# Layer norms whose aggregation adds epsilon through a third group of statistics

**Profiler page.** The page is one execution under the profiler, slowest core; times in us unless marked ns, Lnnn a source line. Parts: engine busy times, 40 slices in busy tenths (PEclk is TensorE's granted clock), DMA queues, the critical chain, the costliest instruction groups (busy, mean ns, idle before and its releaser), DMA issues.

```text
span 147.9 us, 3065 instructions; the slowest of 8 cores (144.7 to 147.9 us)
## 1 busy us (share of the span) xinstructions
PE 139.7 (94%) x872; PEld 114.3 (77%) x872; DVE 127.0 (86%) x367; ACT 107.5 (73%) x197; POOL 110.6 (75%) x215
## 2 busy tenths in 40 slices
PE   7993999999999999999898999999999999999991
PEld 7863776677679997898787776886877778777990
DVE  5206178999999999799999999999999998999981
ACT  3000262946786596699989999999999999998920
POOL 6001999967479974878792998949999999999650
PEclk9998699999999999999999999999999999999999
DMA  2999999980000000000000000112103303338345
GB/s 81 237 93 311 322 317 328 321 338 25 2 0 0 4 2 0 2 4 0 0 0 0 0 7 0 35 38 52 23 0 73 71 0 75 73 71 230 107 131 161
DMA packets 12729, 13.08 MB, mean 88 GB/s; under 512 B 9221, under 2 KB 9919, under 8 KB 12330
## 3 DMA queue, kind: packets, MB, share of 16 engines
q1 hardware_dynamic: 12662, 12.87, 30.7%
q10 hardware_dynamic: 52, 0.03, 0.1%
HBM read 8.75 MB, written 2.05 MB: 73 GB/s over the span
## 4 chain that ended last, share of the span: by engine, by line
PE 67%; DVE 8%; POOL 7%; DMA 6%; ACT 5%; issue 3%; SPq 2%; ACTq 0%; POOLq 0%; DVEq 0%
PE ring L1184 16%; PE ring L1215 10%; PE ring L1337 10%; PE up_ps L1316 8%; PE gate_ps L1316 7%; DMA vec<-in_lns 6%; PE ring L1287 3%; PE ring L1307 3%; PE ring L1269 3%; PE ring L1187 3%; PE ring L1196 2%; POOL rows L511 2%; POOL rows L516 2%; DVE rows L958 2%; PE ring L1207 2%
## 5 line engine op out<-in xcount | busy, mean ns | idle before, releaser
L1184 PE MATMUL ring<-conv_sb,xT 128*125 128x256 f32 x128 | 32.9, 402 | 0.4 <-DMA xT<-in_x_turned 0.2
L1184 PEld LDWEIGHTS ring<-conv_sb,xT 128*125 128x125 f32 x128 | 23.9, 197 | 5.1 <-DMA xT<-in_x_turned 0.5
L1088 DVE TENSOR_TENSOR u<-u,up_ps 125x1024 f32<-125x1024 f32 x16 | 19.4, 1214 | 0.5 <-PE up_ps L1316 0.4
L1093 DVE TENSOR_REDUCE u_max<-u 125x1 f32<-125x1024 f32 x16 | 19.2, 1207 | 0.0
L491 POOL TENSOR_TENSOR rstd<-var_eps,neg_half 125x2 f32<-125x2 f32 x24 | 18.6, 779 | 0.8
L735 ACT ACTIVATE u<-gate_ps,step_gate 125x1024 f32<-125x1024 f32 x16 | 18.0, 1124 | 0.5 <-PE gate_ps L1316 0.3
L1316 PE MATMUL up_ps<-w_tern,qT 128*125 128x512 bf16 x64 | 16.5, 380 | 0.4 <-DVE qT L1075 0.4
L1316 PE MATMUL gate_ps<-w_tern,qT 128*125 128x512 bf16 x64 | 16.5, 380 | 0.0
L1337 PE MATMUL ring<-w_tern,uT 128*125 128x256 bf16 x128 | 16.0, 273 | 0.0
L575 POOL TENSOR_SCALAR u<-u,u_scale 125x1024 f32<-125x1024 f32 x14 | 15.8, 1128 | 0.1
L1337 PEld LDWEIGHTS ring<-w_tern,uT 128*125 128x125 bf16 x128 | 14.2, 137 | 1.1
(11 more groups left out here) (150 smaller groups left out, 385.5 us busy)
## 6 DMA issues: line engine op xcount, KB each, us to landing
xT<-in_x_turned SPq DMA_DIRECT2D x7, 500.0 KB, 11.1
out_rows<-rows SPq DMA_DIRECT2D x7, 224.0 KB
w_raw<-in_w_gate SPq DMA_DIRECT2D x1, 1024.0 KB, 12.6
w_raw<-in_w_up SPq DMA_DIRECT2D x1, 1024.0 KB, 14.6
w_raw<-in_w_down SPq DMA_DIRECT2D x1, 1024.0 KB, 18.3
conv_sb<-in_conv_w SPq DMA_DIRECT2D x2, 256.0 KB, 4.0
xT<-in_x_turned SPq DMA_DIRECT2D x2, 250.0 KB, 4.3
vec<-in_lns SPq DMA_DIRECT2D x1, 256.0 KB, 11.2
```

Of the source, the lines that this page charges most:

```text
L1088: dve.tensor_tensor(u[0:T, i % U_BUFS, :], u[0:T, i % U_BUFS, :], up_ps[0:T, :], ALU.mult).then_inc(signal("times_up", i), 1)
L1093: dve.tensor_reduce(u_max[0:T, i:i + 1], u[0:T, i % U_BUFS, :], AX_X, ALU.max, apply_absolute_value=True).then_inc(signal("u_max", i), 1)
L1184: pe.matmul(dst, xT[:, PAIR * p + n, j, :], conv_sb[:, j, :], start=(j == 0), stop=False)
```

**Old kernel.**

| what | value |
|---|---|
| time, median of 3 runs | 150.3 us (149.79 to 150.56) |
| span of the profiled execution, slowest core | 147.9 us (cores 144.7 to 147.9) |
| TensorE busy | 139.7 us, 94% |
| VectorE busy | 127.0 us, 86% |
| GpSimd busy | 110.6 us, 75% |
| ScalarE busy | 107.5 us, 73% |
| TensorE busy from 35 to 60 us | 25.00 us |
| TensorE busy from 100 to 140 us | 40.00 us |
| chain that ended last | TensorE 67%, VectorE 8%, GpSimd 7%, DMA 6%, ScalarE 5% |

**Task.**

```python
fused = layernorm(einsum('btkc,ock->bto', xp, conv_w) + conv_b, g1, b1)   # norm "1"
h = layernorm(gelu(fused + mean(xp, axis=2)), g2, b2)                     # norm "2"
h = h + attention(layernorm(h))                                           # norm "a"
h = h + ffn(layernorm(h))                                                 # norm "3"
# layernorm: (x - mean) / sqrt(var + 1e-5), over C = 256
# attention: softmax(causal(n qk n^T / 16)) n ov
# ffn: bitlinear(silu(bitlinear(n, w_gate)) * bitlinear(n, w_up), w_down), 256 -> 1024 -> 256
# bitlinear: 8-bit activations by row maximum, ternary weights
```

**Change tried.** The tile of statistics has nine values for each sequence instead of six. The last three are written once, at the start: a group of count 0, mean 0 and summed square 256 epsilon. The aggregation reads all three groups, so what it gives as the variance is variance plus epsilon, and `rstd` reads it directly. The steps `var_eps` of norms 1, a and 3 are gone on both engines, as are those of norm 2 except where the variance comes from a sum of squares (pairs 2 and 3). The aggregation also waits for the semaphore of the fills.

```diff
-        eps = sb("eps", [P, PAIR])
...
-        stats = {k: sb(f"stats{k}", [P, NSEQ, 6]) for k in LNS}
+        stats = {k: sb(f"stats{k}", [P, NSEQ, 9]) for k in LNS}
...
-        var_eps = {k: sb(f"var_eps{k}", [P, NSEQ]) for k in LNS}
+        var_eps = sb("var_eps", [P, NSEQ])
...
-            pool.memset(eps[:, :], LN_EPS)
+            for k in LNS:
+                pool.memset(stats[k][:, :, 6:8], 0.0)
+                pool.memset(stats[k][:, :, 8:9], C * LN_EPS)
...
-                pool.wait_ge(*done(f"moments_{k}", p))
-                pool.tensor_tensor(var_eps[k][0:T, pair(p)], mv[k][0:T, pair(p), 1], eps[0:T, :],
-                                   ALU.add).then_inc(signal(f"var_eps_{k}", p), 1)
...
             def rstd_of(k, p):
-                pool.wait_ge(*done(f"var_eps_{k}", p))
-                pool.tensor_tensor(rstd[k][0:T, pair(p)], var_eps[k][0:T, pair(p)], neg_half[0:T, :],
-                                   ALU.pow).then_inc(signal(f"rstd_{k}", p), 1)
+                squares = k == "2" and has("square_2", PAIR * p)
+                pool.wait_ge(*done("var_eps_2" if squares else f"moments_{k}", p))
+                pool.tensor_tensor(rstd[k][0:T, pair(p)], var_eps[0:T, pair(p)] if squares else mv[k][0:T, pair(p), 1],
+                                   neg_half[0:T, :], ALU.pow).then_inc(signal(f"rstd_{k}", p), 1)
...
-                dve.bn_stats(stats[k][0:T, i, :], src).then_inc(signal(f"stats_{k}", i), 1)
+                dve.bn_stats(stats[k][0:T, i, 0:6], src).then_inc(signal(f"stats_{k}", i), 1)
...
             def moments_of(k, p):
                 for sem_count in both_done(f"stats_{k}", p):
                     dve.wait_ge(*sem_count)
+                dve.wait_ge(filled, 1)
                 dve.bn_aggr(mv[k][0:T, PAIR * p, :], stats[k][0:T, PAIR * p, :])
                 dve.bn_aggr(mv[k][0:T, PAIR * p + 1, :], stats[k][0:T, PAIR * p + 1, :]
                             ).then_inc(signal(f"moments_{k}", p), 1)
...
-                        last = dve.tensor_scalar(var_eps[k][0:T, i:i + 1], mv[k][0:T, i, 1:2], LN_EPS, None, ALU.add)
-                last.then_inc(signal(f"var_eps_{k}", p), 1)
```

More of the change, by code:

```diff
@@ L68 @@
     add_skip:6 stats_1:9 shift_a:1 weight_mean:0 add_skip:7 moments_1:4 weight_steps:0 weight_round:1
-    weight_round:0 center_2:3 scale_1:8 stats_1:11 stats_1:10 sum_x:5 shift_a:0 h_shift:2 var_eps_1:4 stats_a:5
+    weight_round:0 center_2:3 scale_1:8 stats_1:11 stats_1:10 sum_x:5 shift_a:0 h_shift:2 stats_a:5
     scale_1:9 moments_1:5 stats_a:4 moments_a:2 scale_1:11 scale_1:10 weight_ternary:1 stats_1:13 add_skip:10
-    add_skip:11 var_eps_a:2 weight_ternary:0 stats_1:12 stats_2:11 add_skip:8 moments_1:6 scale_1:13 shift_a:2
-    scale_1:12 stats_2:10 moments_2:5 var_eps_2:5 add_skip:9 stats_a:6 neg_max:1 stats_2:8 neg_max:0 stats_2:9
+    add_skip:11 weight_ternary:0 stats_1:12 stats_2:11 add_skip:8 moments_1:6 scale_1:13 shift_a:2
+    scale_1:12 stats_2:10 moments_2:5 add_skip:9 stats_a:6 neg_max:1 stats_2:8 neg_max:0 stats_2:9
     moments_2:4 weight_round:2 sum_x:6 weight_ternary:2 stats_a:7 inv_sum:1 stats_1:14 moments_a:3 add_skip:13
     stats_1:15 moments_1:7 inv_sum:0 add_skip:12 shift_a:3 scale_1:15 add_att:0 stats_3:0 add_att:1 scale_1:14
-    sum_x:7 neg_max:2 stats_3:1 moments_3:0 stats_a:10 inv_sum:2 stats_a:11 moments_a:5 var_eps_a:5 shift_2:4
+    sum_x:7 neg_max:2 stats_3:1 moments_3:0 stats_a:10 inv_sum:2 stats_a:11 moments_a:5 shift_2:4
     stats_3:2 stats_3:3 shift_3:0 moments_3:1 norm_3:1 shift_a:5 stats_2:13 copy_v:3 q_max:0 stats_2:12 q_inv:0
     q_steps:0 add_skip:14 add_skip:15 shift_3:1 q_scale:0 add_att:4 moments_2:6 add_att:5 neg_max:3 stats_3:5
-    stats_a:9 stats_a:8 moments_a:4 stats_3:4 moments_3:2 stats_2:14 var_eps_3:2 q_max:1 shift_a:4 stats_2:15
+    stats_a:9 stats_a:8 moments_a:4 stats_3:4 moments_3:2 stats_2:14 q_max:1 shift_a:4 stats_2:15
     copy_v:5 copy_qT:0 q_inv:1 scale_2:13 neg_max:5 scale_2:12 inv_sum:3 h_finish:6 moments_2:7 stats_a:12 q_max:2
@@ L110 @@
 GPSIMD_ORDER = """
[L111 to L120, removed]
+    sum_x:1 rstd_1:0 sum_x:2 attn_lo:0 rstd_1:1 rstd_2:0 sum_x:3     rstd_1:2 attn_lo:1 rstd_2:1 center_2:2 rstd_a:0 rstd_1:3     rstd_a:1 var_eps_2:2 rstd_2:2 shift_2:2 h_scale:2 var_eps_2:3 hT_lo:1 rstd_2:3 rstd_1:5 shift_2:3
@@ new lines @@
+    hT_lo:0 rstd_1:4 rstd_a:2 h_scale:3 h_shift:3 rstd_2:5 rstd_1:6 shift_2:5 hT_lo:2     rstd_a:3 h_scale:5 h_shift:5 add_att:3 rstd_2:4 add_att:2 rstd_3:0     rstd_a:5 rstd_3:1 rstd_1:7 h_scale:4 h_shift:4 q_round:0 q_round:1     rstd_a:4 rstd_2:6 rstd_3:2 shift_3:2 rstd_2:7 q_scale:1 q_round:2 shift_2:7 q_round:3     rstd_a:6 h_scale:7 q_steps:1 q_scale:2 h_shift:7 rstd_3:3 shift_3:3 q_round:5 hT_lo:6 q_steps:2
+    q_round:4 q_scale:3 rstd_a:7 rstd_3:5 shift_a:7 q_round:7 q_round:6 u_round:0
@@ L121 @@
+    shift_3:5 q_steps:3 u_scale:1 hT_lo:7 rstd_3:4 shift_3:4 u_round:1 q_scale:5 q_round:11 u_round:3
     q_steps:4 u_round:2 q_round:10 q_round:9 q_round:8 down_step:0 q_steps:5 q_int:5 down_step:1 down_step:4
-    add_att:12 add_att:13 u_scale:4 u_scale:5 u_round:4 add_att:15 var_eps_3:6 u_round:5 rstd_3:6 add_att:14
-    shift_3:6 u_scale:7 u_round:6 down_step:6 add_ffn:0 var_eps_3:7 rstd_3:7 u_round:7 down_step:7 q_scale:6
+    add_att:12 add_att:13 u_scale:4 u_scale:5 u_round:4 add_att:15 u_round:5 rstd_3:6 add_att:14
@@ L124 @@
+    shift_3:6 u_scale:7 u_round:6 down_step:6 add_ffn:0 rstd_3:7 u_round:7 down_step:7 q_scale:6
     q_round:12 q_round:13 shift_3:7 q_steps:6 down_step:5 u_scale:8 add_ffn:1 u_round:8 u_scale:9 add_ffn:2
@@ L476, in center_2, with var_eps_2 @@
                                    ALU.mult).then_inc(signal("center_2", p), 1)
[L478 to L482, removed]
-                                       ALU.add).then_inc(signal(f"var_eps_{k}", p), 1)
-                    return
-                pool.wait_ge(*done(f"moments_{k}", p))
-                pool.tensor_tensor(var_eps[k][0:T, pair(p)], mv[k][0:T, pair(p), 1], eps[0:T, :],
-                                   ALU.add).then_inc(signal(f"var_eps_{k}", p), 1)
+            def var_eps_2(p):
+                for sem_count in both_done("square_2", p):
+                    pool.wait_ge(*sem_count)
+                pool.tensor_scalar(var_eps[0:T, pair(p)], sq_sum[0:T, pair(p)], 1.0 / C, LN_EPS, ALU.mult,
+                                   ALU.add).then_inc(signal("var_eps_2", p), 1)
             def rstd_of(k, p):
-                pool.wait_ge(*done(f"var_eps_{k}", p))
-                pool.tensor_tensor(rstd[k][0:T, pair(p)], var_eps[k][0:T, pair(p)], neg_half[0:T, :],
-                                   ALU.pow).then_inc(signal(f"rstd_{k}", p), 1)
+                squares = k == "2" and has("square_2", PAIR * p)
+                pool.wait_ge(*done("var_eps_2" if squares else f"moments_{k}", p))
+                pool.tensor_tensor(rstd[k][0:T, pair(p)], var_eps[0:T, pair(p)] if squares else mv[k][0:T, pair(p), 1],
+                                   neg_half[0:T, :], ALU.pow).then_inc(signal(f"rstd_{k}", p), 1)
             def shift_of(k, p):
@@ L593, in _ @@
                      "u_round": u_round, "u_int": u_int, "add_ffn": add_ffn,
[L594 to L597, removed]
+                     "var_eps_2": var_eps_2,
+                     "rstd_1": lambda p: rstd_of("1", p), "rstd_2": lambda p: rstd_of("2", p),
+                     "rstd_a": lambda p: rstd_of("a", p), "rstd_3": lambda p: rstd_of("3", p),
                      "shift_2": lambda p: shift_of("2", p), "shift_a": lambda p: shift_of("a", p),
@@ L1151, in _ @@
                      "stats_3": lambda i: stats_of("3", i), "moments_3": lambda p: moments_of("3", p),
-                     "var_eps_1": lambda p: var_eps_of("1", p), "var_eps_2": lambda p: var_eps_of("2", p),
-                     "var_eps_a": lambda p: var_eps_of("a", p), "var_eps_3": lambda p: var_eps_of("3", p),
                      "shift_2": lambda p: shift_of("2", p), "shift_a": lambda p: shift_of("a", p),
```

**Estimate beforehand.** TensorE was taken to bound the kernel, so only its idle time, 1.22 us, could shrink. Additions on the chain, 0.7 us, less 0.3 us given back, made 0.4 us: 150.3 - 0.4 = 149.9 us, within 149.1 to 150.9 us.

**After the run.** New time over old: 0.9937, so faster.

Over 20 runs of each, the kernel took 149.71 us after the change and 150.47 us before, by the medians. The ratio is 0.9937 with a 95% interval of 0.9909 to 0.9965, or 0.95 us less, between 0.5 and 1.4 us. It counts fast runs alone and so leaves out eight of the 20 after the change, one of 169.99 us (one die at a lower clock) and seven of 150.53 to 151.03 us, a range in which seven of the runs before lie too. It may therefore show a little too much: with only the run of 169.99 us left out, the means are 149.82 and 150.34 us, 0.51 us apart. A second comparison on the chip gave 149.34 us against 150.26 us, a ratio of 0.9953 (0.9918 to 0.9988).

The account below looks back on a forecast made before the run.

Parts of the forecast that it names:

- two sizes that were both too high: Chain between 66 and 92 us: 0.7 us of removed additions, less 0.3 us for VectorE's longer aggregations and added wait.
- likeliest case: Whole kernel: measured time within 0.5% of the time before, chance 0.58.
- what bounds the kernel, and that only TensorE's waits can shrink: Where the change acts, TensorE bounds and does no less work; only its idle time, 1.22 us, can shorten.
- 0.7 us of additions on the chain: Between 66 and 92 us, removed additions on the chain count 0.20, 0.21, 0.16 us and a fourth about as much.
- VectorE's 0.20 us: Chain between 66 and 92 us: VectorE's removed addition counts 0.20 us of the some 0.7 us.
- GpSimd's first term: Chain between 66 and 92 us: a removed GpSimd addition counts 0.21 us of the some 0.7 us.
- The fourth term: Chain between 66 and 92 us: a fourth removed addition, about as much as the 0.20, 0.21 and 0.16 us.
- The third: Chain between 66 and 92 us: a removed GpSimd addition counts 0.16 us of the some 0.7 us.
- 0.3 us given back by the wider aggregation and the added wait: On VectorE, busy 19.4 of 20 us in both stages, these give back 0.3 of the 0.7 us.
- idle time as the measure of what there is to gain: In the two stages where most norms run, TensorE's idle 0.94 + 0.28 = 1.22 us caps the gain.
- The rival way, slower through VectorE: VectorE: 0.05 to 0.1 us a pair adds 1 to 1.5 us, less 0.7: about 151.0 us; slower by over 0.5%: 0.16.

**Why the forecast of a small gain was right, and which terms were off.**

**The main cause.** The change is faster because additions in front of the reciprocal square root left the chain that feeds TensorE, GpSimd's above all. From the last convolution matmul to the last down matmul, TensorE took 86.66 us before and 86.06 us after, on every core within 0.03 us of these means. With all 30 additions back it took 86.71 us and the time was that of the kernel before (ratio 1.000, 0.9961 to 1.0039). With GpSimd's 25 alone back it took 86.60 us, with its 13 later ones alone 86.59 us, and with VectorE's five alone 86.20 us.

That the time came out as forecast is in part luck. The forecast's range, 149.1 to 150.9 us, was wide enough for a gain of 1.2 us or a loss of 0.6 us, and its middle came from two sizes that were both too high and partly cancelled. Its likeliest case, a change within 0.5%, had a chance of 0.58, and a gain of over 0.5% one of 0.26. The measured ratio, 0.9937, lies in the second and the repeated one, 0.9953, in the first, with intervals that reach into both.

**Held: what bounds the kernel, and that only TensorE's waits can shrink.** The forecast said that TensorE bounds the kernel and that the change only lets its data come sooner. Most of the removed work bought nothing. GpSimd's busy time fell by 3.4 us, from 110.6 to 107.2 us, and the kernel by under 1 us. One addition, that of norm 3 for the fourth pair near 87 us, accounts for 0.26 us: put back alone, it delayed its rstd by 0.27 us and lengthened TensorE's part from 86.06 by 0.26 us. Behind it stand a rstd, two shifts, two normalizations, a table load of 1.28 us and the exponentials, with no slack up to TensorE. The Trainium skill's page "ScalarE: Activation LUTs", section "What ACT_TABLE_LOAD costs", gives 1283 ns for the load itself; the trace agrees, with 1.28 us.

**Held in size, not in its make-up: 0.7 us of additions on the chain.** The forecast took 0.20 us of VectorE's and 0.21, 0.16 and about as much of GpSimd's from the chain between 66 and 92 us. Putting all 30 back costs 0.64 us, GpSimd's 25 alone 0.54 us and VectorE's five alone 0.14 us. The shares overlap a little, as their sum of 0.68 us shows. Compared start by start with the changed kernel, as the mean of the eight cores, TensorE falls behind at three places alone, and from the last of them to the end this changes by at most 0.01 us:

| kernel | behind at the up projection near 78 us | behind the transposes near 83 us | at the transposes of the probabilities near 92 us |
|---|---|---|---|
| before | 0.12 us | 0.23 us | 0.60 us |
| all 30 additions back | 0.13 us | 0.24 us | 0.63 us |
| VectorE's five back | 0.13 us | 0.13 us | 0.13 us |
| GpSimd's 25 back | 0.01 us | 0.25 us | 0.54 us |
| GpSimd's later 13 back | 0.01 us | 0.24 us | 0.54 us |
| one back (norm 3, fourth pair) | 0.01 us | 0.01 us | 0.26 us |

So VectorE's 0.20 us was worth 0.12 us. GpSimd's first term, 0.21 us, is at most 0.11 us of the gain: near 83 us TensorE's transposes begin just behind GpSimd's rounding, which stands behind that addition in its list. No run put this addition back alone. The fourth term, about 0.2 us, measured 0.26 us. The third, 0.16 us, has at most the rest, 0.11 of the 0.37 us that TensorE gains between 83 and 92 us. In the changed kernel GpSimd, with that addition out, sits idle for 0.27 us until ScalarE's rows are there (core 6):

```profile
83.96 1.27 POOL L502 TENSOR_TENSOR rows<-rows,vec 125x512 f32<-125x512 f32 x1 [0.27 <-ACT rows L623]
```

**Mis-sized: 0.3 us given back by the wider aggregation and the added wait.** With everything else as before, these two cost 0.05 us. An aggregation went from 176 to 189 ns, and VectorE, busy for 19.4 of 20 us, was not what TensorE waited for at most of these steps. With 0.05 in place of 0.3 us, the forecast's own sum gives 0.65 us, against 0.60 us found from the last convolution matmul on. So this is the term that made the forecast gain of 0.4 us smaller than the measured one (0.5 us by the means of nearly all runs, 0.95 us by the ratio of 0.9937, and 0.7 us in a second comparison). The rest of the distance from 149.9 to 149.71 us is small beside the scatter; the forecast also started from 150.3 us where the kernel before measured 150.47 us.

**Failed: idle time as the measure of what there is to gain.** The forecast took TensorE's idle time from 60 to 100 us, 1.22 us, as the most there was to gain. The gain stayed below it, but idle time does not measure a gain: it fell by only 0.40 us (0.12 and 0.28) while TensorE's starts moved forward by 0.60 us. At the transposes of the probabilities the trace shows 0.28 us of idle time, and without it they began 0.37 us sooner after the step in front of them (0.93 in place of 1.30 us). That step's four matmuls count as busy for 1.03 us in both kernels, so in the changed one the transposes begin 0.10 us before its end. A wait takes this overlap away inside time that counts as busy. The Trainium skill says in "Perfetto Trace Analysis", section "Identifying the Most-Contended Engine", that matmul busy share is not a good measure of how close a kernel is to the roofline, because pipelined instructions look smaller in the trace. The trace agrees that busy time misses a part of what there is to gain, 0.60 us against 0.40 us.

**Left out: the early part.** The forecast looked at nothing ahead of 35 us. On five cores of the execution before, the convolutions waited 0.6 to 1.3 us for the bank that VectorE frees; after the change seven cores waited 0.3 to 0.9 us, and with all additions back five waited 1.2 us. With GpSimd's 12 earlier additions out and the later ones back, it was 0.3 to 1.6 us, so that run doesn't bear the cause out. Nor does the second trace of the changed kernel, where it was 0.4 to 1.3 us on four cores. With all 25 of GpSimd's additions back it was 1.1 to 1.7 us on four, and with VectorE's five alone 0.4 to 0.6 us on five: GpSimd's earlier additions may lengthen this wait, but it scatters too much to show it. The slower cores of the execution before, 1, 5 and 7, had no such wait: they waited 2.4 to 2.8 us for `zx` instead, and their clock was 0.93 to 0.95 of full speed in the first 15 us. Whether an early gain reaches the slowest core stays open. The measured differences, 0.5 to 0.95 us by the way of counting and 0.7 us in the second comparison, don't ask for one: the intervals (0.5 to 1.4, and 0.2 to 1.2 us) hold the 0.6 us alone.

**The rival way, slower through VectorE,** would have needed 1 to 1.5 us from the aggregation and the wait. Its own terms, 0.05 to 0.1 us on about 15 pairs, give 0.75 to 1.5 us. They cost 0.05 us in all.

**What to carry to other kernels.**

Price a small removed instruction by what it holds up on the chain to the bound engine, its duration plus the gap behind it (0.19 us and 0.27 us here), and expect little from those that aren't on that chain: GpSimd's 12 earlier additions had no share in this stretch. Count a wait of TensorE a little above its idle time, since the overlap of matmuls is lost as well. Where spans scatter by some microseconds from loads and clock, find a stretch of the bound engine's list that lies behind the scatter, and compare its length on all cores: here its mean shows differences of 0.05 us, where the times of 10 to 20 runs leave 0.4 us or more open.

**What the runs showed of the hardware.**

- A group of count 0 and summed square 256 epsilon in the aggregation raises the variance over 256 values by epsilon, and nine values in place of six cost 13 ns on the first and 3 ns on the second aggregation of a pair.
- A GpSimd instruction on 125 by 2 values took 0.19 us, and the next one, which needed its result, began 0.27 us after its start.
- From the last convolution matmul on, TensorE's list took the same on the eight cores of the changed kernel to 0.04 us, although the part in front of it was up to 4 us longer on some.
